# Rows of 32 tiles fetched one by one by SyncE in a graph-attention kernel

## The chip, the cores and the metric

The kernel runs on one core of a Trainium2 chip. The core has five engines with an instruction stream each: TensorE (PE), VectorE (DVE), ScalarE (ACT), GpSimd (POOL) and SyncE (SP); 16 DMA engines move data between DRAM and the on-chip memory. The metric is the device time of one execution in microseconds (us).

## The reference, cut to what matters

Graph attention over N = 12500 nodes of 128 features and E = 412500 edges (src, dst), then a layer norm of the residual:

```
q = (X @ Wq)[src];  k = (X @ Wk)[dst]          # 64 wide
e = tanh(q + k);    scores = e @ Wphi
scores = scores - max(scores)
w = exp(scores);    denom = segment_sum(w, src)
alpha = w / (denom[src] + 1e-9)
msg = alpha * ((X @ Wy_w + Wy_b)[dst] + e @ We)
x = layernorm(X + segment_sum(msg, src))
```

What matters here is `[dst]`: for every edge a row of a table, 64 numbers of k and 128 of x, has to come from DRAM, at an address that only the data tell.

## The kernel before

The first part, up to about 1150 us, builds `table` in DRAM (12501 rows of 192 floats, 768 bytes) and sorts the edges by blocks of 128 source nodes into a list in DRAM. The edges of the list lie in tiles of 128, one edge to a partition; four tiles (QUAD) are a step, four steps a chunk. Here 3288 tiles are used, 822 steps.

The main part is one pass over the steps, written out by hand for each engine, without a loop. For each step q:

- GpSimd (`gpsimd_steps`, L1292) gathers the rows: one indirect DMA per tile (L1308) takes 128 row numbers from a column of `gidx` and brings 128 rows of `table` into `slot[:, q % 9]`. Before it reuses a slot it waits for `totalled` of step q - 9.
- SyncE (`sync_steps`, L1277) runs once per chunk: it waits until the one-hots of the chunk two before are made (two buffers, LOB = 2), then loads the list of sources in their blocks, broadcast to all partitions (L1284), into `lob`.
- PE (`tensor_steps`, L1317) fetches q by one-hots (L1332, twelve matmuls per step, the operand's column taken from a register) and sums the weighted rows (L1344); the end of the sums of a step is `totalled`.
- DVE (`vector_steps`, L1382) makes the one-hots of a chunk from `lob` (L1380, at step 1 of the chunk before), adds q and k after `wait_for_rows` (L1238; the add is L1395), makes scores and adds the sums into their blocks (L1429). Once per chunk `load_blocks` loads sixteen numbers into registers ahead of L1429.
- ACT takes the tanh and makes the weighted one-hots.

Every eighth step up to q = 668 (q = 4, 12, ...; AHEAD_STEPS = 84) is "ahead": its rows were gathered by GpSimd during the sort (L1069) and stored by SyncE to `ahead_rows` in DRAM. GpSimd skips such a step in the main part; SyncE loads its 384 KB into the slot with one DMA (L1290), one chunk before it is due and after `totalled` says that the slot is free. From step 672 on all steps are gathered in the main part. 806 steps are in the straight part, the rest behind branches on the number of tiles used. `tile_of` (L1118) says which tile of the list a step works on. A last part of some 75 us computes the output.

Of the kernel before, what the change touches and what calls it, by code (L numbers as in the profile page):

```python
# [4 lines left out]
PARTS = 128  # L5
COLS = 64
UNIT = 16
QUAD = 4
# [3 lines left out]
QUADS_PER_CHUNK = CHUNK // QUAD  # L12
# [21 lines left out]
def gnn_program(nc, x, src, dst, Wq, Wk, Wphi, Wy_w, Wy_b, We, out):  # L34
    f32, i32, u32 = mybir.dt.float32, mybir.dt.int32, mybir.dt.uint32
# [3 lines left out]
    N, D = x.shape  # L39
# [7 lines left out]
    ROW = A + D  # L47
# [26 lines left out]
    AHEAD_EVERY, AHEAD_AT = 8, 4  # L74
    AHEAD_STEPS = 84
    AHEAD = AHEAD_STEPS * QUAD
    OPENING = 5
    AHEAD_BLOCKS = -(-((AHEAD_GROUPS * TPG * PARTS + NB * GAP) // PARTS) // PARTS)
    FIRST_ROW = NTS + AHEAD_BLOCKS * PARTS
    assert AHEAD_GROUPS * TPG <= EW and (AHEAD_GROUPS * TPG * PARTS - NB * (PARTS - 1)) // PARTS >= AHEAD + OPENING * QUAD  # L80
# [7 lines left out]
    table = nc.dram_tensor("table", (N + 1, ROW), f32).ap()  # L88
    slist = nc.dram_tensor("sorted_list", (LIST + 2 * AHEAD_BLOCKS * PARTS * PARTS, 1), i32).ap()
    assert AHEAD_BLOCKS * PARTS >= COLS  # L90
    ahead_rows = nc.dram_tensor("rows_gathered_ahead", (AHEAD_STEPS, PARTS, QUAD * ROW), f32).ap()
    lolist = nc.dram_tensor("src_in_block_list", (NTS, PARTS), bf16).ap()

    ctx = ExitStack()
# [4 lines left out]
    def sem(name):  # L99
        return ctx.enter_context(nc.semaphore(name))  # L100

    with ctx:  # L102
# [976 lines left out]
        gidx = sb(lists, "dst_rows", [PARTS, NTS], i32)  # L1079
        lo = sb(lists, "src_in_block", [PARTS, NTS], f32)  # L1080
        RING, LOB = 9, 2
        FIRST = 5
        SCORES, OHW = 3, 4
        STEP_ROWS = QUAD * PARTS
# [29 lines left out]
        def ahead(q):  # L1114

            return q % AHEAD_EVERY == AHEAD_AT and q // AHEAD_EVERY < AHEAD_STEPS

        def tile_of(q):  # L1118

            if ahead(q):  # L1120
                return q // AHEAD_EVERY * QUAD
            return AHEAD + (q - sum(ahead(k) for k in range(q))) * QUAD
# [72 lines left out]
        def tensor_lists(e):  # L1195
            e.wait_ge(rows_float_vector, 1)
            for n, i in enumerate(LOADS):
# [8 lines left out]
                for j in range(min(4, NR - i)):  # L1206
# [3 lines left out]
        gathered = [sem(f"gathered_{i}") for i in range(RING)]  # L1210
        lows_loaded = [sem(f"src_in_block_rows_loaded_{i}") for i in range(LOB)]
        ahead_loaded, sums_cleared = sem("rows_ahead_loaded"), sem("sums_cleared")
        distances_made, onehots_T_made = sem("src_distances_made"), sem("src_onehots_T_made")
        queried, added_qk, tanh_made = sem("queried"), sem("added_qk"), sem("tanh_made")
        times_phi, scored, scores_shifted, weighted = sem("times_phi"), sem("scored"), sem("scores_shifted"), sem("weighted")
# [2 lines left out]
        steps_over = {k: sem(f"steps_over_{k}") for k in ENGINES}  # L1218
        arrive = {k: sem(f"pass_over_{k}") for k in ENGINES if k != "sync"}
        leave = {k: sem(f"pass_next_{k}") for k in ENGINES if k != "sync"}  # L1220
        pass_sems = [*gathered, *lows_loaded, ahead_loaded, sums_cleared, distances_made, onehots_T_made, queried, added_qk, tanh_made,
                     times_phi, scored, scores_shifted, weighted, totalled, accumulated, row_max, core_max, shift_made, *steps_over.values()]
        QK, SM = bank[0:2], bank[3:8]
        KEYS_AFTER, SCORES_AFTER, SUMS_AFTER, ADDED_AFTER = 2, 3, 4, 6
# [2 lines left out]
        PART = 2  # L1227
        NPARTS = NTS // (PART * QUAD)
        SURE = min(NPARTS, -(-NT // (PART * QUAD)))
# [3 lines left out]

        def landed_upto(n):

            return sum(16 * QUAD * (not ahead(k)) for k in range(n % RING, n + 1, RING))

        def wait_for_rows(e, q):  # L1238
            if ahead(q):
                e.wait_ge(ahead_loaded, 16 * (q // AHEAD_EVERY + 1))  # L1240
            else:
                e.wait_ge(gathered[q % RING], landed_upto(q))
# [31 lines left out]
            part_of_pass(0, SURE * PART, SURE * PART)  # L1274
            more(SURE)

        def sync_steps(e, first, end, limit):  # L1277
            for q in range(-(-first // QUADS_PER_CHUNK) * QUADS_PER_CHUNK, min(end, limit), QUADS_PER_CHUNK):
                c = q // QUADS_PER_CHUNK
                if c >= LOB:  # L1280
                    e.wait_ge(onehots_T_made, c - LOB + 1)
                for q0, n in [(q, 1), (q + 1, QUADS_PER_CHUNK - 1)] if ahead(q) else [(q, QUADS_PER_CHUNK)]:
                    o, t = (q0 - q) * STEP_ROWS, tile_of(q0)
                    e.dma_start(lob[:, c % LOB, o:o + n * STEP_ROWS], lolist[t:t + n * QUAD, :].rearrange("(a t) e -> a (t e)", a=1)  # L1284
                                .to_broadcast([PARTS, n * STEP_ROWS])).then_inc(lows_loaded[c % LOB], 16)
                b = q - QUADS_PER_CHUNK
                if b >= 0 and ahead(b):
                    if b >= RING:
                        e.wait_ge(totalled, b - RING + 1)
                    e.dma_start(slot[:, b % RING, :, 0:ROW], ahead_rows[b // AHEAD_EVERY].rearrange("p (j d) -> p j d", d=ROW)).then_inc(ahead_loaded, 16)  # L1290

        def gpsimd_steps(e, first, end, limit):  # L1292
            for q in range(first, min(end, limit)):
                if ahead(q):
                    continue
                r = q % RING
                if tile_of(q) - AHEAD == OPENING * QUAD:
                    e.wait_ge(list_rows_made, 1)
                if q == FIRST:
                    e.wait_ge(lows_taken, 1)  # L1300
                if q >= RING:
                    e.wait_ge(totalled, q - RING + 1)
                if tile_of(q) >= HEAD * PARTS > tile_of(q) - QUAD:
                    e.wait_ge(list_rows_made, 2)
                for j in range(QUAD):
                    t = tile_of(q) + j
                    rows = opening_rows[:, t - AHEAD:t - AHEAD + 1] if t - AHEAD < OPENING * QUAD else gidx[:, t:t + 1]
                    e.indirect_dma_start(slot[:, r, j, 0:ROW], None, table,  # L1308
                                         bass.IndirectOffsetOnAxis(ap=rows.bitcast(u32), axis=0)).then_inc(gathered[r], 16)
# [133 lines left out]
        def pass_count(e, name):  # L1443
            reg = e.alloc_register(f"passes_{name}")
            e.reg_load(reg, passes[0:1, 0:1])
            used_reg = e.alloc_register(f"tiles_used_{name}")
            e.reg_load(used_reg, used[0:1, 0:1])
            return e.snap(reg, min_val=1, max_val=2), e.snap(used_reg, min_val=0, max_val=NTS)
# [170 lines left out]
        @block.sync  # L1619
        def _(e):  # L1620
            sync_early(e)
            fence(e, "sync", 1)
            sync_plan(e)
            fence(e, "sync", 2)
            sync_sort(e)
            fence(e, "sync", 3)
            sync_lists(e)
            fence(e, "sync", 4)
            rounds, used_tiles = pass_count(e, "sync")
            with e.Fori(0, rounds):  # L1630
                in_parts(e, lambda first, end, limit: sync_steps(e, first, end, limit), used_tiles, None)
                over(e, "sync")
                for s in arrive.values():
                    e.wait_ge(s, 1)
                for s in (*arrive.values(), *pass_sems):
                    e.sem_clear(s)
                for s in leave.values():
                    e.sem_inc(s, 1)
            sync_final(e)
# [102 lines left out]
```

## Time and profile before

| | |
|---|---|
| Median of 3 runs | 4981.25 us (4979.22 to 5002.22) |
| The profiled execution, its own time | 4969.34 us |
| Its span, first to last instruction | 4966.9 us |
| Mean granted clock of TensorE | 0.828 of full speed |
| Gathers of the main part (L1308) | 2932, 952 ns each |
| Ready steps loaded by SyncE (L1290) | 84, 384 KB each |
| Lists loaded by SyncE (L1284) | 290 issues |

The span is what the profiler saw of one execution; the medians are of other executions of the same program. PE, PEld (weight loads), DVE, ACT and POOL stand for the engines; SPq is SyncE's queue, whose rows are the issues of DMAs: their length is the time that SyncE was held by an issue, not that of the transfer. "<-issue" after idle time means that the engine waited for nothing that the profile shows; register and branch instructions are not shown. In the timeline neighbouring rows of one line are merged, with their number as x3; the time of a merged row then runs from the first start to the last end.

### The profile page before, as it was taken

Reading aid. Unit: us, or ns where it says so; the run is one execution under the profiler, and the core shown is the slowest. Engines: PE = TensorE matmul, PEld = TensorE weight load, DVE = VectorE, ACT = ScalarE, POOL = GpSimd, SP = SyncE. Lnnn points to the kernel's source line nnn. Section 1 sums busy time; section 2 is a strip of 40 time slices with the busy share of each in tenths; the row PEclk is TensorE's granted clock in tenths of the full one; section 3 lists DMA queues with packets and bytes.
Section 4 is the critical chain, followed back from the end, with each engine's and each line's share of the span. In section 5 each row is a group of like instructions: output and inputs, shape, how many; then the busy total and the mean of one; then the engine's idle time right before and its main releaser. Section 6 shows DMA issues by size and latency. Waiting matters only on the chain. (4 is left out here: it accounts for less than half of the span.)

```text
span 4966.9 us, 102082 instructions
## 1 busy us (share of the span) xinstructions
PE 4034.3 (81%) x25913; PEld 3137.2 (63%) x25913; DVE 3361.4 (68%) x8227; ACT 3625.4 (73%) x14080; POOL 3474.0 (70%) x3658
## 2 busy tenths in 40 slices
PE   8799999985878788878777878888888877777787
PEld 7555655554666666666666666666666666666667
DVE  7799999995666666666666666666666665555557
ACT  3699999995777777777777777777777766666665
POOL 0026777777777777777777777777777777777774
PEclk9899999996788887878778778788777777677768
DMA  3303333234444444444444444444444443333334
GB/s 100 79 5 57 96 97 100 91 105 142 119 121 119 122 121 119 122 119 122 119 125 116 121 120 122 120 122 119 122 118 122 119 121 109 105 105 105 105 101 121
DMA packets 395885, 545.24 MB, mean 110 GB/s; under 512 B 142733, under 2 KB 304559, under 8 KB 395071
## 3 DMA queue, kind: packets, MB, share of 16 engines
q0 software_dynamic: 165920, 325.81, 24.4%
q1 hardware_dynamic: 229406, 212.79, 13.7%
q8 instruction: 252, 4.13, 0.3%
q14 instruction: 307, 2.51, 0.2%
HBM read 489.18 MB, written 54.29 MB: 109 GB/s over the span
## 5 line engine op out<-in xcount | busy, mean ns | idle before, releaser
L1308 POOL DMA_INDIRECT gathered<-table,dst_rows x2932 | 2791.5, 952 | 895.0 <-issue 888.0
L1332 PE MATMUL bank<-q_parts,src_onehots_T 128*128 x9864 | 1284.1, 214 | 727.3 <-DVE gathered L1395 694.8
L1344 PE MATMUL bank<-gathered,weighted_onehots 128*128 128x193 f32 x6576 | 1781.4, 427 | 36.8 <-DVE block_sums L1429 34.1
L1332 PEld LDWEIGHTS bank<-q_parts,src_onehots_T 128*128 128x128 bf16 x9864 | 944.3, 101 | 1245.4 <-issue 994.8
L1429 DVE TENSOR_TENSOR block_sums<-block_sums,bank 128x193 f32 x3288 | 1166.4, 355 | 579.0 <-issue 213.9
L1344 PEld LDWEIGHTS bank<-gathered,weighted_onehots 128*128 128x128 f32 x6576 | 1435.3, 248 | 93.5 <-DVE block_sums L1429 77.2
L1365 ACT ACTIVATE weighted_onehots<-src_distances,score_less_shift 128x128 f32<-128x128 bf16 x3288 | 1050.1, 390 | 26.9
L1373 ACT ACTIVATE src_distances<-row_to,src_in_block 128x128 bf16<-128x128 f32 x3288 | 1037.5, 386 | 0.0
L1355 ACT ACTIVATE gathered<-gathered 128x256 f32<-128x256 f32 x822 | 343.4, 418 | 828.0 <-DVE gathered L1395 826.9
L1395 DVE TENSOR_TENSOR gathered<-bank,gathered 128x256 f32<-128x256 f32 x822 | 346.8, 422 | 857.2 <-DMA gathered<-table,dst_rows 851.9
L1006 ACT ACTIVATE places_past_far<-bank,stat 128x98 bf16<-128x98 f32 x2727 | 889.3, 785 | 9.2 <-PE bank L1031 7.0
L1006 ACT ACTIVATION_READ_ACCUMULATOR places_past_far<-bank,stat 128x1 f32 x2727 | 880.7, 651 | 0.0
L1054 POOL DMA_INDIRECT sorted_list<-sorted_groups,unit_destinations x248 | 272.0, 1097 | 284.6 <-DVE sorted_groups L969 209.6
L1359 ACT ACTIVATE score_less_shift<-scores,stat 128x4 f32<-128x4 f32 x822 | 243.0, 296 | 263.4 <-DVE scores L1407 259.4
L1031 PE MATMUL bank<-block_onehots,before_far 128*128 128x392 bf16 x806 | 409.6, 508 | 0.0
L1038 PE MATMUL bank<-col_records,row_onehots 128*128 128x128 f16 x3223 | 402.8, 298 | 5.3 <-DVE col_records L942 5.3
L1038 PEld LDWEIGHTS bank<-col_records,row_onehots 128*128 128x128 bf16 x3223 | 374.9, 117 | 45.9 <-issue 26.6
L1069 POOL DMA_INDIRECT rows_ahead<-table,dst_rows_ahead x336 | 325.1, 968 | 102.4 <-issue 101.5
L1407 DVE TENSOR_REDUCE scores<-e_times_phi 128x4 f32<-128x256 f32 x822 | 345.5, 420 | 28.6
L1030 PE MATMUL bank<-base_parts_flat,ones_in_rows_and 128*128 128x392 bf16 x806 | 283.0, 351 | 78.7 <-ACT places_past_far L1006 38.8
L1405 DVE TENSOR_TENSOR e_times_phi<-gathered,bank 128x256 f32<-128x256 f32 x822 | 337.6, 411 | 2.3 <-ACT gathered L1355 1.5
L937 DVE TENSOR_TENSOR row_onehots<-place_row,bank 128x3584 bf16<-128x3584 bf16 (+1 forms) x125 | 233.5, 1869 | 0.0
(240 smaller groups left out, 2268.1 us busy)
## 6 DMA issues: line engine op xcount, KB each, us to landing
src_in_block_rows<-src_in_block_list SPq DMA_DIRECT2D x122, 512.0 KB
gathered<-table,dst_rows POOLq DMA_INDIRECT x2932
rows_gathered_ahead<-rows_ahead SPq DMA_DIRECT2D x84, 384.0 KB
src_in_block_rows<-src_in_block_list SPq DMA_DIRECT2D x84, 384.0 KB
gathered<-rows_gathered_ahead SPq DMA_DIRECT2D x84, 384.0 KB
src_in_block_rows<-src_in_block_list SPq DMA_DIRECT2D x84, 128.0 KB
table<-in_x SPq DMA_DIRECT2D x4, 1562.5 KB
x_in<-in_x SPq DMA_DIRECT2D x24, 256.0 KB, 2.8
```

The lines of the kernel that those rows point to most:

```text
L1006: made = e.activation(past_far[:, k % 3, j, :], PL[b % len(PL)][:, j * NB:(j + 1) * NB], ACT.Relu, bias=NEAR, accum_out=pos[:, g % 2, t0 + ...
L1031: e.matmul(o, before_far[:, :], hot[:, g % 2, c, h0 // PB, :, 0:mt].rearrange("p b t -> p t b"), start=False, stop=True).then_inc(placed, 1)
L1038: made = e.matmul(O[:, 0:2 * COLS], hotr[:, k, t // PB, :, t % PB], recc[:, k, :, t // PB, :, t % PB], start=c + t == 0, stop=c * SORT_CHU ...
L1308: e.indirect_dma_start(slot[:, r, j, 0:ROW], None, table, bass.IndirectOffsetOnAxis(ap=rows.bitcast(u32), axis=0)).then_inc(gathered[r], 16)
L1332: made = e.matmul(QK[q % len(QK)][:, j * A:(j + 1) * A], ohT[:, c % 2, o:o + PARTS], q3[:, part_ * A:NB * 3 * A - (2 - part_) * A][:, bass ...
L1344: made = e.matmul(SM[h % len(SM)][:, o:o + SUMS], ohw[:, q % OHW, j, :], slot[:, r, j, A:SLOT], start=True, stop=True)
L1355: e.activation(slot[:, r, :, ROW:ROW + A], slot[:, r, :, ROW:ROW + A], ACT.Tanh).then_inc(tanh_made, 1)
L1365: made = e.activation(ohw[:, q % OHW, j, :], off[:, q % 2, j, :], ACT.Exp, bias=shifted[:, q % 3, j:j + 1], scale=-APART)
L1373: made = e.activation(off[:, q % 2, j, :], row1[:, :], ACT.Abs, bias=lo[:, t:t + 1], scale=-1.0)
L1395: e.tensor_tensor(slot[:, r, :, ROW:ROW + A], QK[q % len(QK)][:, 0:QUAD * A].rearrange("p (j f) -> p j f", f=A), slot[:, r, :, 0:A], ALU.a ...
L1407: e.tensor_reduce(score[:, c % SCORES, q % QUADS_PER_CHUNK * QUAD:(q % QUADS_PER_CHUNK + 1) * QUAD], ephi[:, :, :], AX.X, ALU.add).then_in ...
L1429: e.tensor_tensor(sums[:, bass.ds(b, SUMS)], sums[:, bass.ds(b, SUMS)], SM[(q * 2 + j // 2) % len(SM)][:, o:o + SUMS], ALU.add).then_inc(a ...
```

## The change

Eight more steps (FETCHED_STEPS), q = 676, 684, ... 732, get their rows from `ahead_rows`, which has eight more places. Their rows are not gathered by GpSimd but copied by SyncE during the main part: in each chunk from 1 on, after its other work, SyncE takes six partitions of a fetched step (ROWS_A_CHUNK). For each it loads four row numbers from `gidx` into registers and issues four DMAs, each of one row of 768 bytes from `table` to its place in `ahead_rows`, DRAM to DRAM: 24 rows per chunk, 1024 partitions in 171 chunks. At the first partition of a new step SyncE waits until all 512 rows of the step before have landed. GpSimd leaves these eight steps out; SyncE loads each with one DMA as it loads a step gathered ahead, after a wait for its rows; DVE waits for that load.

```diff
+    FETCHED_STEPS = 8
...
-    ahead_rows = nc.dram_tensor("rows_gathered_ahead", (AHEAD_STEPS, PARTS, QUAD * ROW), f32).ap()
+    ahead_rows = nc.dram_tensor("rows_gathered_ahead", (AHEAD_STEPS + FETCHED_STEPS, PARTS, QUAD * ROW), f32).ap()
...
+        def fetched(q):
+
+            return q % AHEAD_EVERY == AHEAD_AT and 0 <= q // AHEAD_EVERY - AHEAD_STEPS < FETCHED_STEPS
...
+        rows_fetched = [sem(f"rows_fetched_{i}") for i in range(2)]
+        fetched_upto = lambda s: 16 * STEP_ROWS * (s // 2 + 1)
+        ROWS_A_CHUNK = 6
...
-            return sum(16 * QUAD * (not ahead(k)) for k in range(n % RING, n + 1, RING))
+            return sum(16 * QUAD * (not ahead(k) and not fetched(k)) for k in range(n % RING, n + 1, RING))
 
         def wait_for_rows(e, q):
-            if ahead(q):
+            if ahead(q) or fetched(q):
                 e.wait_ge(ahead_loaded, 16 * (q // AHEAD_EVERY + 1))
...
+        def fetch_rows(e, regs, c):
+            for n in range((c - 1) * ROWS_A_CHUNK, min(c * ROWS_A_CHUNK, FETCHED_STEPS * PARTS)):
+                s, p_ = n // PARTS, n % PARTS
+                if s and p_ == 0:
+                    e.wait_ge(rows_fetched[(s - 1) % 2], fetched_upto(s - 1))
+                t = tile_of((AHEAD_STEPS + s) * AHEAD_EVERY + AHEAD_AT)
+                e.load(regs, gidx[p_:p_ + 1, t:t + QUAD])
+                for j in range(QUAD):
+                    row = e.snap(regs[j], min_val=0, max_val=N)
+                    e.dma_start(ahead_rows[AHEAD_STEPS + s][p_:p_ + 1, j * ROW:(j + 1) * ROW], table[bass.ds(row, 1), :]).then_inc(rows_fetched[s % 2], 16)
...
                 b = q - QUADS_PER_CHUNK
-                if b >= 0 and ahead(b):
+                if b >= 0 and (ahead(b) or fetched(b)):
+                    if fetched(b):
+                        s = b // AHEAD_EVERY - AHEAD_STEPS
+                        e.wait_ge(rows_fetched[s % 2], fetched_upto(s))
                     if b >= RING:
                         e.wait_ge(totalled, b - RING + 1)
                     e.dma_start(slot[:, b % RING, :, 0:ROW], ahead_rows[b // AHEAD_EVERY].rearrange("p (j d) -> p j d", d=ROW)).then_inc(ahead_loaded, 16)
+                if c:
+                    fetch_rows(e, regs, c)
...
             for q in range(first, min(end, limit)):
-                if ahead(q):
+                if ahead(q) or fetched(q):
                     continue
```

## Rows read from the trace of the kernel before

**Rows 1.** The page, busy time of each engine and share of the span

```profile
PE 4034.3 (81%) x25913; PEld 3137.2 (63%) x25913; DVE 3361.4 (68%) x8227; ACT 3625.4 (73%) x14080; POOL 3474.0 (70%) x3658
```

**Rows 2.** Busy time by stretch: PE, PEld, DVE, ACT, POOL, clock, DMA share, GB/s

```profile
1180.00:1200.00 20.00, 13.79 (x104) 11.78 (x105) 13.55 (x25) 16.44 (x43) 13.87 (x15) 0.56 0.61 187
...
1186.00:4180.00 2994.00, 2411.57 (x13678) 1943.22 (x13678) 1840.51 (x5111) 2135.18 (x6834) 2267.11 (x2381) 0.80 0.42 121
...
2000.00:2500.00 500.00, 401.37 (x2286) 322.07 (x2285) 307.76 (x856) 357.57 (x1145) 378.76 (x399) 0.81 0.42 121
...
4300.00:4500.00 200.00, 153.49 (x798) 123.30 (x797) 108.51 (x299) 126.06 (x400) 151.27 (x161) 0.74 0.36 106
```

**Rows 3.** Groups by line: the gather, busy, mean ns, idle before

```profile
L1308 POOL DMA_INDIRECT gathered<-table,dst_rows x2932 | 2791.5, 952 | 895.0 <-issue 888.0
```

**Rows 4.** Line L1308 alone: what GpSimd waited for, us and times

```profile
  PE bank L1344: 7.0, 17
```

**Rows 5.** Waits of SyncE's queue: us in total, times, longest

```profile
SPq L1284 <- DVE src_onehots_T L1380: 2657.8, 203, 31.4
SPq L1290 <- PE bank L1344: 814.3, 83, 11.0
```

**Rows 6.** Timeline of SyncE, about two chunks: start, us, line, what

```profile
2000.99 0.52 SPq L1290 DMA_DIRECT2D gathered<-rows_gathered_ahead  x1
2006.82 0.80 SPq L1284 DMA_DIRECT2D src_in_block_rows<-src_in_block_list  x2
2007.18 0.43 SPq L1284 DMA_DIRECT2D src_in_block_rows<-src_in_block_list  x1
...
2025.64 0.32 SPq L1284 DMA_DIRECT2D src_in_block_rows<-src_in_block_list  x1
```

**Rows 7.** Timeline of SyncE at the start of the program

```profile
4.85 0.58 SPq L222 DMA_DIRECT2D we_bias<-in_L_gnn_We  x1
5.47 0.44 SPq L223 DMA_DIRECT2D we_bias<-in_L_gnn_Wy_b  x1
5.95 0.34 SPq L224 DMA_DIRECT2D phi<-in_L_gnn_Wphi  x1
```

**Rows 8.** Timeline of PE: twelve matmuls and the first of the next line

```profile
2024.42 1.60 PE L1332 MATMUL bank<-q_parts,src_onehots_T 128*128 x12 [1.60 <-DVE gathered L1395]
2025.94 0.40 PE L1344 MATMUL bank<-gathered,weighted_onehots 128*128 128x193 f32 x1
```

**Rows 9.** Timeline of DVE where it loads sixteen numbers

```profile
2011.51 0.17 DVE L1410 TENSOR_REDUCE chunk_max<-scores 128x1 f32<-128x16 f32 x1
2012.87 0.36 DVE L1429 TENSOR_TENSOR block_sums<-block_sums,bank 128x193 f32 x1 [1.20 <-issue]
```

**Rows 10.** Timeline of DVE: the one-hots of two chunks that share a buffer

```profile
2005.99 0.80 DVE L1380 TENSOR_SCALAR src_onehots_T<-src_in_block_rows,partition_number_from 128x2048 bf16<-128x2048 bf16 x1
...
2040.00 0.75 DVE L1380 TENSOR_SCALAR src_onehots_T<-src_in_block_rows,partition_number_from 128x2048 bf16<-128x2048 bf16 x1
```

**Rows 11.** DMA issues: times, KB each, median us from issue to landing

```profile
x_in<-in_x SPq DMA_DIRECT2D x24, 256.0 KB, 2.8
...
src_in_block_list<-block_sums SPq DMA_DIRECT2D x1, 832.0 KB, 5.5
...
we_bias<-in_L_gnn_Wy_b SPq DMA_DIRECT2D x1, 0.5 KB
```

**Rows 12.** Timeline of DVE: the one-hots of chunks 2, 3 and 5

```profile
1193.46 0.93 DVE L1380 TENSOR_SCALAR src_onehots_T<-src_in_block_rows,partition_number_from 128x2048 bf16<-128x2048 bf16 x1
...
1206.57 0.75 DVE L1380 TENSOR_SCALAR src_onehots_T<-src_in_block_rows,partition_number_from 128x2048 bf16<-128x2048 bf16 x1
...
1233.80 0.86 DVE L1380 TENSOR_SCALAR src_onehots_T<-src_in_block_rows,partition_number_from 128x2048 bf16<-128x2048 bf16 x1
```

**Rows 13.** Timeline of GpSimd: a gather that waited for a slot

```profile
1197.37 0.94 POOL L1308 DMA_INDIRECT gathered<-table,dst_rows  x1 [2.17 <-PE bank L1344]
```

**Rows 14.** The page, DMA queues: packets, MB, share of 16 engines

```profile
q1 hardware_dynamic: 229406, 212.79, 13.7%
```

More of the change, by code:

```diff
@@ L1212, in gnn_program @@
         ahead_loaded, sums_cleared = sem("rows_ahead_loaded"), sem("sums_cleared")
+        rows_fetched = [sem(f"rows_fetched_{i}") for i in range(2)]
+        fetched_upto = lambda s: 16 * STEP_ROWS * (s // 2 + 1)
+        ROWS_A_CHUNK = 6
+        fetch_from = lambda s: 1 + -(-s * PARTS // ROWS_A_CHUNK)
+        assert all(fetch_from(s + 1) + 1 < ((AHEAD_STEPS + s) * AHEAD_EVERY + AHEAD_AT) // QUADS_PER_CHUNK for s in range(FETCHED_STEPS))
         distances_made, onehots_T_made = sem("src_distances_made"), sem("src_onehots_T_made")
@@ L1220, in gnn_program @@
         leave = {k: sem(f"pass_next_{k}") for k in ENGINES if k != "sync"}
-        pass_sems = [*gathered, *lows_loaded, ahead_loaded, sums_cleared, distances_made, onehots_T_made, queried, added_qk, tanh_made,
+        pass_sems = [*rows_fetched, *gathered, *lows_loaded, ahead_loaded, sums_cleared, distances_made, onehots_T_made, queried, added_qk, tanh_made,
                      times_phi, scored, scores_shifted, weighted, totalled, accumulated, row_max, core_max, shift_made, *steps_over.values()]
@@ L1275, in in_parts, with sync_steps @@
             more(SURE)
-        def sync_steps(e, first, end, limit):
+        assert SURE * PART > (AHEAD_STEPS + FETCHED_STEPS) * AHEAD_EVERY
+        def fetch_rows(e, regs, c):
[8 more added lines that the diff above has]
+                    e.dma_start(ahead_rows[AHEAD_STEPS + s][p_:p_ + 1, j * ROW:(j + 1) * ROW], table[bass.ds(row, 1), :]).then_inc(rows_fetched[s % 2], 16)
+        def sync_steps(e, regs, first, end, limit):
             for q in range(-(-first // QUADS_PER_CHUNK) * QUADS_PER_CHUNK, min(end, limit), QUADS_PER_CHUNK):
@@ L1629, in _ @@
             rounds, used_tiles = pass_count(e, "sync")
+            regs = [e.alloc_register(f"row_number{i}") for i in range(QUAD)]
             with e.Fori(0, rounds):
-                in_parts(e, lambda first, end, limit: sync_steps(e, first, end, limit), used_tiles, None)
+                in_parts(e, lambda first, end, limit: sync_steps(e, regs, first, end, limit), used_tiles, None)
                 over(e, "sync")
```

## The prediction

> **What bounds the kernel now.** I read the page's busy times first [rows 1]: no engine is busy for the whole span, so shares of the span settle nothing. Next, the table of stretches [rows 2]. A step is four tiles of 128 edges. Where one step in eight comes ready-made (2000 to 2500 us), GpSimd issues 399 gathers in 500 us, one every 1.253 us; in the last part, where all four tiles of every step are gathered (4300 to 4500 us), it issues 161 in 200 us, one every 1.242 us. The pitch is the same although PE, DVE and ACT are less busy in the second stretch, so those three are not what sets it. The row of the gather by line and its waits say why [rows 3, 4]: a gather is on record as 952 ns of work, and 888.0 of the 895.0 us of idle time before gathers are "issue", time in which GpSimd waited for nothing. For a slot to be freed it waited only 7.0 us in all, 17 times. So the 2932 gathers, one after another, set the pace of the main part: a step with four gathers takes 4 x 1.253 = 5.01 us, and eight steps with 28 gathers take 28 x 1.253 = 35.1 us.
>
> Then the engine that gets the new work. SyncE's waits [rows 5] are long: 2657.8 us for a buffer of the lists and 814.3 us for a slot. It is nearly free. Its issues in two chunks [rows 6] cost 0.32, 0.80 for two, and 0.52 us: 1.64 us per 35.1 us. So the question is whether 48 row copies and 12 loads of registers fit into the other 33.4 us.
>
> **What it removes.** 32 of the 2932 gathers. Each takes its full pitch off the engine that sets the pace: 32 x 1.253 = 40.1 us. Steps 676 to 732 then run like the ones before them, 35.1 us for eight instead of 40.1. That the other engines can follow at this pace is shown by the long stretch of [rows 2]: 2381 gathers in 2994 us, 1.257 us each, for the whole part with ready steps.
>
> **What it adds on SyncE.** In chunks 1 to 171, six groups, each one load of four row numbers and four copies of 768 bytes. The trace has no copy whose address comes from a register, and no load of a register on SyncE, so each is bounded.
>
> The copy: SyncE's issues that follow each other at once lie 0.36 us apart (2006.82 to 2007.18, [rows 6]), or 0.62 and 0.48 us (starts 4.85, 5.47, 5.95, [rows 7]); the middle one of the three moves half a kilobyte [rows 11], not far from a row. From it to the next is 0.48 us. Bounds 0.36 and 0.62; I take 0.48.
>
> The address: PE takes the column of each of its twelve matmuls from a register, and twelve with their weight loads take 2025.94 - 2024.42 = 1.52 us [rows 8], 0.127 us each with everything. A register step costs between nothing and 0.13; I take 0.06, since most of 0.127 must be the matmul.
>
> The load: once per chunk DVE loads sixteen numbers before its sums, and stands still for 1.20 us there [rows 9]. Four numbers cost nothing at least, and at most the whole gap if it does not depend on the count. I take a quarter, 0.30, the gap being for sixteen.
>
> A group is 4 x (0.48 + 0.06) + 0.30 = 2.46 us, a chunk 14.8 us, two chunks 12 x 2.46 + 1.64 = 31.2 us of the 35.1. It fits, with 3.9 us to spare. From below it is 12 x 1.44 + 1.64 = 18.9; from above, 4 x 0.75 + 1.20 = 4.2 a group, 52 us. The point that decides is a group of (35.1 - 1.64) / 12 = 2.78 us, and my value is only 0.32 below it.
>
> One rule of the Trainium skill speaks against the load's price. "Runtime: NRT & Kernel Launch", section Instruction fetch mechanics, puts a register load at some 200 ns per register; an estimate from it is 0.8 us for four, a group of 2.96 and 37.2 us for two chunks, which does not fit. The sixteen in 1.20 us of [rows 9] are 75 ns each, so the trace of another engine does not agree.
>
> **What is queued behind the copies.** SyncE works in order: behind the copies of chunk c stands the list for chunk c+1, behind every second one also the load of a ready step. A list is issued when the one-hots two chunks back are made (list at 2006.82 in [rows 6], one-hots at 2005.99 in [rows 10]) and is wanted two chunks later (2040.00), 34.0 us. Landing takes some 4 us, between the 2.8 us of 256 KB and the 5.5 us of 832 KB [rows 11]. So SyncE may be 29 us late at no cost. The alternation of 15 and 20 us chunks, the wait of 814.3 / 83 = 9.8 us for a slot, which then comes later anyway, and the seven waits for the rows of the step before to land (a few us each, [rows 11]) all vanish in that.
>
> The start has less cover. Before, chunks 2, 3 and 5 are wanted at 1193.46, 1206.57 and 1233.80 [rows 12]. With copies from about 1176.7 the list of chunk 2 goes out at 1191.5, of chunk 3 at 1207, of chunk 5 at 1238; with 4 us of landing they are 2, 4 and 8 us late. The engines behind are catching up with GpSimd there ((1233.80 - 1193.46) / 3 = 13.4 us a chunk against 35.1 / 2 = 17.5), so most of that is free. GpSimd meets its full ring once, 2.17 us at 1197.37 [rows 13], and this grows by about the first lateness. I take 3 us, bounds 0 and 8.
>
> The DMA engines are 0.42 busy [rows 2]. 4096 copies, each cut into as many pieces as it adds to its semaphore, 16, would be 65,536 packets; at the 13.7% x 16 x 4966.9 / 229406 = 47 ns of a packet of SyncE's queue [rows 14] that is 3.1 ms over 16 engines and 3000 us, 0.06 more. The gathers' pitch did not answer to 0.42 against 0.36, nor at 0.61 (15 gathers in 20 us between 1180 and 1200, with the 2.17 us wait in it [rows 2, 13]), so I add nothing. The eight more loads of ready steps (0.52 us each) fall after the copies, when SyncE is free.
>
> **Sum.** -40.1 + 3 = -37 us. The profiled execution took 4969.34 us (span 4966.9), so its like becomes 4932; the median of the runs shown is 4981.25, 12 us above, and becomes 4944. I predict 4944.
>
> **The rivals.**
> (a) SyncE becomes the bound. The place is the end of a chunk's copies; from a group of 2.78 us on SyncE falls behind, after 29 us of lateness DVE waits for its list, and then GpSimd for a slot. Each pair of chunks costs 12 x group + 1.64 - 35.1, 85.5 times, less 29 and less the 40 saved. At 2.86 us it breaks even, at 3.0 us it is 85.5 x 2.54 - 69 = +148, about 5130; at the whole gap of 1.20 for a load, a group of 3.36, +520, about 5500. For it: the margin is 13% of a group, from prices of other kinds of instruction. Against it: a row copy is as small as the issue I priced it by, and the next issue after a small one (5.95, 0.34 us) is short. Chance 0.33: 0.06 near break-even, 0.27 clearly slower. With the skill's 200 ns per register the same mechanism would give 85.5 x 2.1 - 69 = +110, about 5090; by [rows 9] I give that price 0.1, which is within the 0.33.
> (b) The gathers get dearer by the many small packets. At 1% more, 2900 x 0.0125 = 36 us, and the gain is gone: about 4980, no change. For it: the copies share the 16 engines for 3000 us. Against it: the pitch is the same at three levels of traffic [rows 2]. Chance 0.05, 0.03 of it within 0.5%.
> (c) The gathers removed were hidden anyway, so the time stays at 4981. Against it stands the 7.0 us in which GpSimd waited for anybody [rows 4]; chance 0.02.
>
> **How the numbers follow.** 0.5% is 25 us, about what a measurement of this kernel can tell from no change. The forecast has 0.60: all group costs below about 2.8 us end at -43 to -25, own range 4938 to 4956. Within 0.5%: 0.06 + 0.03 + 0.02 = 0.11. Slower: 0.27 + 0.02 = 0.29. The range must reach into (a), as far as a group of 3.0 us, and leaves out what lies above (0.16) and a little below: 4930 to 5130.
>
> **What would show it.** Right: 2900 rows of the gather at the same 0.95 us and 0.30 us; steps 676 to 732 at 35 us for eight; SyncE's wait for one-hots shrinks to a few us per pair of chunks; 24 copies in a chunk within 15 us, 0.54 us apart, with 0.3 us more at each fourth. Wrong: if the copies lie more than 0.62 us apart, or the gap at the fourth is near 1 us, SyncE has no wait left, DVE's one-hots wait for the list, and GpSimd waits for slots in the first 171 chunks. Then the time is read from SyncE's chunk, not from the gathers.

## The result, and the profile after

The changed kernel takes 5414.24 us in the median (5410.94 to 5418.85, 4 runs) beside 4988.05 us for the kernel before (4 runs): a ratio of 1.0855, 95% interval [1.0831, 1.0879]. It is 8.5% slower. I had predicted 4944, with a range up to 5130; rival (a), SyncE as the bound, is what happened, at a price above my range. The profiled execution took 5410.94 us (span 5408.9 against 4966.9, +442.0).

The page's first part and its DMA queue, to be read against [rows 1, 14]. Every engine is busy for about as long as before, or less, in a longer span, so none of those five became the bound. The queue of SyncE carries 135,296 packets more: 32 for each of the 4096 copies, 16 of 48 bytes and 16 of 4, and 528 for each of the eight more loads of ready steps.

```profile
PE 3993.4 (74%) x25913; PEld 3158.2 (58%) x25913; DVE 3336.4 (62%) x8227; ACT 3573.2 (66%) x14080; POOL 3445.6 (64%) x3626
...
q1 hardware_dynamic: 364702, 219.34, 15.3%
```

The table of stretches, as in [rows 2]. The first two lie in the part in which SyncE copies rows, the third behind it (the last copy goes out at 4657.6 us).

```profile
1186.00:4180.00 2994.00, 2053.38 (x11740) 1704.04 (x11739) 1562.53 (x4385) 1793.17 (x5871) 1950.79 (x2050) 0.71 0.45 105
...
2000.00:2500.00 500.00, 347.50 (x1988) 286.55 (x1986) 264.73 (x745) 302.65 (x991) 328.45 (x345) 0.71 0.44 104
...
4700.00:5000.00 300.00, 232.60 (x1321) 185.71 (x1321) 177.86 (x494) 206.78 (x661) 227.44 (x239) 0.82 0.41 114
```

Between 2000 and 2500 us GpSimd issues 345 gathers where it issued 399, one every 1.449 us instead of 1.253. Behind the copies it is back at 300 / 239 = 1.255 us. So the time was lost while SyncE copied, and only there.

The gather by line, beside [rows 3]; then the waits of three engines, beside [rows 4, 5] (us in total, times, longest).

```profile
L1336 POOL DMA_INDIRECT gathered<-table,dst_rows x2900 | 2763.4, 953 | 1366.2 <-issue 822.0 <-PE bank L1372 544.1
```

```profile
DVE src_onehots_T L1408 <- DMA src_in_block_rows<-src_in_block_list: 1140.9, 169, 8.8
...
POOL gathered L1336 <- PE bank L1372: 544.1, 203, 7.5
```

```profile
SPq L1307 <- DVE src_onehots_T L1408: 520.4, 32, 31.4
...
SPq L1315 <- PE bank L1372: 47.2, 5, 9.5
```

This is the chain in three readings. SyncE's wait for a free list buffer, 2657.8 us before, is 520.4 us in 32 waits, all of them later than 4600 us; its wait for a slot fell from 814.3 to 47.2. Between 1200 and 4600 us it waits for nothing but the landing of a step's rows, 9.6 us in the seven waits that I had forecast. DVE now waits 1140.9 us, in 169 chunks, for the list that SyncE issues late. And GpSimd waits 544.1 us for a slot (7.0 before), because the steps that hold the slots are finished late. GpSimd's own balance gives the whole loss: busy time 2763.4 - 2791.5 = -28.1, issue time 822.0 - 888.0 = -66.0, slots 544.1 - 7.0 = +537.1, together +443.0 of the span's +442.0.

SyncE's timeline over two chunks, beside [rows 6]. A row with x24 runs from the start of the first copy to the end of the last.

```profile
2011.56 0.57 SPq L1307 DMA_DIRECT2D src_in_block_rows<-src_in_block_list  x1
2012.18 0.59 SPq L1316 DMA_DIRECT2D gathered<-rows_gathered_ahead  x1
2013.31 18.66 SPq L1298 DMA_DIRECT2D rows_gathered_ahead<-table  x24
2032.03 1.05 SPq L1307 DMA_DIRECT2D src_in_block_rows<-src_in_block_list  x2
```

Twenty-four copies need 18.66 us with their loads, more than a whole chunk of 17.6. SyncE goes from copies to list to copies without a pause. The single instructions of a group, by line: count, then ns as smallest/median/largest. L1295 is the load of four numbers; L1297 and the MOVE make the address; the last is the copy.

```profile
L1295 SPq TENSOR_LOAD <-dst_rows x1024: 293/304/747, 1174.1 to 4655.1; - x171
```

```profile
L1297 SPq FUSED_REGOPS  x4096: 44/44/61, 1174.5 to 4657.5; - x196
```

```profile
L1298 SPq MOVE rows_gathered_ahead<-table x4096: 29/29/38, 1174.6 to 4657.6; - x196
L1298 SPq DMA_DIRECT2D rows_gathered_ahead<-table x4096: 492/492/1961, 1174.6 to 4657.6; - x196
```

From the start of one copy to the next in a group the median is 0.684 us (0.044 + 0.029 + 0.492 and three gaps of about 0.04). A group starts 3.07 us after the one before in the median, 3.18 on average. Last, DVE's one-hots, beside [rows 10]: they stand 19.56 and 20.63 us apart now, and each one waited for its list.

```profile
1997.29 0.75 DVE L1408 TENSOR_SCALAR src_onehots_T<-src_in_block_rows,partition_number_from 128x2048 bf16<-128x2048 bf16 x1 [7.62 <-DMA src_in_block_rows<-src_in_block_list]
...
2016.85 0.75 DVE L1408 TENSOR_SCALAR src_onehots_T<-src_in_block_rows,partition_number_from 128x2048 bf16<-128x2048 bf16 x1 [5.95 <-DMA src_in_block_rows<-src_in_block_list]
...
2037.48 0.75 DVE L1408 TENSOR_SCALAR src_onehots_T<-src_in_block_rows,partition_number_from 128x2048 bf16<-128x2048 bf16 x1 [6.93 <-DMA src_in_block_rows<-src_in_block_list]
```

Over chunks 20 to 150 the mean distance of the one-hots, which I call the chunk's pitch, is 20.43 us; before it was 17.60. 171 x 2.83 - 40 = +444 us is the span's +442.0.

### The profile page after: what moved, and what is told of

It is laid out like the page before. It is cut to its first block and busy times, and to the rows that moved or that the text cites. A ratio compares the mean times of both kernels' runs of the same rounds, so it can differ in the third digit from the quotient of the medians.

```text
span 5408.9 us, 115382 instructions
## 1 busy us (share of the span) xinstructions
PE 3993.4 (74%) x25913; PEld 3158.2 (58%) x25913; DVE 3336.4 (62%) x8227; ACT 3573.2 (66%) x14080; POOL 3445.6 (64%) x3626
## 5 line engine op out<-in xcount | busy, mean ns | idle before, releaser
L1336 POOL DMA_INDIRECT gathered<-table,dst_rows x2900 | 2763.4, 953 | 1366.2 <-issue 822.0
L1372 PE MATMUL bank<-gathered,weighted_onehots 128*128 128x193 f32 x6576 | 1917.4, 449 | 1088.4 <-DVE block_sums L1457 1085.4
L1372 PEld LDWEIGHTS bank<-gathered,weighted_onehots 128*128 128x128 f32 x6576 | 1517.9, 262 | 1176.7 <-DVE block_sums L1457 1155.2
L1360 PE MATMUL bank<-q_parts,src_onehots_T 128*128 x9864 | 1176.0, 217 | 162.3 <-DVE gathered L1423 131.3
L1360 PEld LDWEIGHTS bank<-q_parts,src_onehots_T 128*128 128x128 bf16 x9864 | 893.7, 104 | 582.8 <-issue 367.2
L1408 DVE TENSOR_SCALAR src_onehots_T<-src_in_block_rows,partition_number_from 128x2048 bf16<-128x2048 bf16 x206 | 158.5, 770 | 1147.9 <-DMA src_in_block_rows<-src_in_block_list 1140.9
```

The costliest lines, as they stand in the source:

```text
L1336: e.indirect_dma_start(slot[:, r, j, 0:ROW], None, table, bass.IndirectOffsetOnAxis(ap=rows.bitcast(u32), axis=0)).then_inc(gathered[r], 16)
L1360: made = e.matmul(QK[q % len(QK)][:, j * A:(j + 1) * A], ohT[:, c % 2, o:o + PARTS], q3[:, part_ * A:NB * 3 * A - (2 - part_) * A][:, bass ...
L1372: made = e.matmul(SM[h % len(SM)][:, o:o + SUMS], ohw[:, q % OHW, j, :], slot[:, r, j, A:SLOT], start=True, stop=True)
```

## The experiments

The leading theory, S: SyncE's instructions for a chunk take longer than the 17.6 us that GpSimd leaves, and nothing else matters. Its rivals: T, the traffic of the 4096 copies makes the gathers or the lists slow; later, that each copy is dear because it is cut into 16 pieces (P), because its address comes from a register (R), or because it ends in DRAM (D). The pitches below are all taken over chunks 20 to 150.

**The same copies without loads and registers.** Each copy reads a fixed row of the table, so the eight steps get other rows than the data name; their number, size, destination and order stay.

```diff
-                e.load(regs, gidx[p_:p_ + 1, t:t + QUAD])
...
-                    row = e.snap(regs[j], min_val=0, max_val=N)
-                    e.dma_start(ahead_rows[...], table[bass.ds(row, 1), :])...
+                    row = (QUAD * n + j) * 3 % N
+                    e.dma_start(ahead_rows[...], table[row:row + 1, :])...
```

> Left out: the 4096 copies take rows at fixed addresses in place of those the data name, with no register loaded or computed; number, size and traffic of the copies stay. Theory S (SyncE's issue time per chunk sets the pace): a copy costs its 0.492 us and a gap of some 0.05, so a chunk is 24 x 0.545 + about 1.4 = 14.5 us, under the 17.5 us of the gathers; no wait on the lists is left and the time is that of the forecast, about 4950 (4935 to 4965). Theory T (the traffic of 65,536 small pieces delays gathers and lists): nothing is taken from the traffic, so about 5410 as with the change.

Measured: 4949.24 us, ratio 0.9939 [0.9915, 0.9963]. SyncE's timeline and its copy by line:

```profile
1998.58 17.04 SPq L1297 DMA_DIRECT2D rows_gathered_ahead<-table  x24
2015.66 0.58 SPq L1306 DMA_DIRECT2D src_in_block_rows<-src_in_block_list  x1
2016.29 0.57 SPq L1315 DMA_DIRECT2D gathered<-rows_gathered_ahead  x1
2016.90 15.88 SPq L1297 DMA_DIRECT2D rows_gathered_ahead<-table  x24
```

```profile
L1297 SPq DMA_DIRECT2D rows_gathered_ahead<-table x4096: 467/590/2380, 1175.9 to 4158.4; - x196
```

All 4096 copies are there, and the kernel is faster than before: T falls as the cause of the loss. The pitch is 17.67 us; SyncE's work just fits. I had expected 0.545 us for a copy and no waits for lists; the bare copies start 0.632 us apart in the median, and DVE still waits 103.0 us for lists, 31 times. Loads and addresses brought the pitch to 20.43.

**One load for each chunk.** The six groups of a chunk use the numbers of its first load.

```diff
+                if n % ROWS_A_CHUNK == 0:
                     e.load(regs, gidx[p_:p_ + 1, t:t + QUAD])
```

> Left out: five of the six register loads of a chunk, so the copies take the rows of the first partition of the six. Theory S: a chunk loses 5 x (0.309 + about 0.07) = 1.9 us of its 20.4 and is 18.5; against 17.53 that is 1.0 x 171 = 171 us, less the 40 of the gathers and some 12 of slack, about 5105 (5060 to 5150). Theory T: as many copies, about 5410.

Measured: 5149.44 us, ratio 1.0319 [1.0281, 1.0357], inside the forecast; 24 copies take 16.23 us in the first chunk shown, 17.0 on average.

```profile
2010.00 16.23 SPq L1299 DMA_DIRECT2D rows_gathered_ahead<-table  x24
2026.29 0.57 SPq L1308 DMA_DIRECT2D src_in_block_rows<-src_in_block_list  x1
2026.90 1.05 SPq L1317 DMA_DIRECT2D gathered<-rows_gathered_ahead  x1
2028.83 13.53 SPq L1299 DMA_DIRECT2D rows_gathered_ahead<-table  x20
```

The pitch is 18.86 us, 1.57 less than the changed kernel's: five loads at 0.31. Then 171 x (18.86 - 17.60) - 40 = +175, and the span grew by 5144.7 - 4966.9 = 177.8. The time follows the sum of SyncE's instructions.

**SyncE kept busy without copies.** The kernel before, with 42 loads and register additions in chunks 1 to 171 and one copy at their end; GpSimd gathers all rows.

```diff
+            for n in range(LOADS_A_CHUNK):
+                e.load(regs[0:QUAD], gidx[n:n + 1, c * CHUNK:c * CHUNK + QUAD])
+                e.reg_alu(regs[QUAD], regs[QUAD], regs[0], ALU.add)
...
+            e.dma_start(ahead_rows[AHEAD_STEPS]..., table[bass.ds(row, 1), :]).then_inc(row_kept, 16)
```

> The kernel before, all gathers on GpSimd, with SyncE kept busy: 42 register loads, each added to a register, and one row copy in each of chunks 1 to 171. Theory S: 42 x 0.44 + 0.8 + 1.35 = 20.5 us a chunk, 171 x (20.5 - 17.53) less some 12 of slack = about +495, so about 5480 (5350 to 5550), with the lists late and GpSimd waiting for slots as with the change. Theory T: 171 copies are nothing, so the time of the kernel before, about 4985.

Measured: 5162.71 us, ratio 1.0347 [1.0313, 1.0381]. The size was missed: a load with its addition takes 0.39 us here and not 0.44, so the pitch is 18.75 and not 20.5. The mechanism was not: the same waits as in the changed kernel appear, with no row copied but one.

```profile
POOL gathered L1322 <- issue: 863.9, 2827, 3.0
DVE src_onehots_T L1394 <- DMA src_in_block_rows<-src_in_block_list: 860.3, 171, 7.4
...
POOL gathered L1322 <- PE bank L1358: 220.9, 125, 4.9
```

171 x (18.75 - 17.60) = +197. From the one-hots of chunk 1 to those of chunk 171 this execution took 3179.7 us against 2972.6 before, 207 more; the rest of the 213 by which the span grew lies ahead of the first copy, as its main part began 21 us later (first one-hots at 1205.65 against 1184.15 us). In the same kernel the granted clock is 0.73 of full speed between 2000 and 3000 us (0.81 before), like the 0.71 of the changed one, each a mean of stretches at 1.2 and at 2.4 GHz: it fell where PE waits more, almost without copies.

**Fewer rows in a chunk.** Five groups and six steps, or four groups and five steps.

```diff
-    FETCHED_STEPS = 8
+    FETCHED_STEPS = 6
...
-        ROWS_A_CHUNK = 6
+        ROWS_A_CHUNK = 5
```

> Five groups (20 rows) in a chunk in place of six, and six fetched steps in place of eight; nothing is left out. Theory S: a chunk is 20.4 - 3.18 = 17.2 us, just under 17.53, so SyncE keeps up and 24 gathers are saved, 30 us, less a few at the start: about 4960 (4945 to 4980), faster than before. Theory T: five sixths of the traffic, so about five sixths of the loss, 5340.

> Four groups (16 rows) in a chunk and five fetched steps; nothing is left out. Theory S: SyncE's chunk is 17.2 - 3.2 = 14 us, far under 17.55, and 20 gathers are saved, 25 us. If only the pace of SyncE mattered and the start cost 3 us as forecast: 4980 - 22 = 4958, less gain than five groups' steps would give (30). If the late lists of the first chunks cost what the trace with five groups shows (the one-hots of chunk 10 at 1338.3 against 1321.1 before), fewer copies there lose less, some 8 us: about 4963. Both are within the noise of each other, so the answer is read from the one-hots of chunk 10.

Measured: 4960.24 us, ratio 0.9947 [0.9928, 0.9966], and 4963.38 us, ratio 0.9981 [0.9967, 0.9995]. With five groups the pitch is 17.61 us, and GpSimd waits 15.5 us for slots instead of 544.1. Both beat the kernel before, the second by a hair. Five groups gained some 19 us of the 30 that 24 gathers are worth, four groups 15 of 25. With four groups the one-hots of chunk 10 stand 138.9 us after those of chunk 1, 3 us later than before (136.2), so there the start costs little; the missing part of the gain is lost later.

**Five groups, begun at chunk 10.** Is the rest lost at the start, where the engines still catch up with GpSimd?

```diff
-                if c:
+                if c >= FETCH_AT:
                     fetch_rows(e, regs, c)
```

> Five groups and six fetched steps as before, but the first copies in chunk 10 in place of chunk 1. Theory S with a costly start: with five groups from chunk 1 the one-hots of chunk 10 came 17 us late, and 12 of it were still missing at chunk 171; without that the whole 24 x 1.253 = 30 us is left: 4980 - 30 = 4950 (4944 to 4956), and the one-hots of chunk 10 stand at 1321 as before. If the start costs 3 us as forecast: no better than with the start at chunk 1, about 4960.

Measured: 4960.47 us, ratio 0.996 [0.9947, 0.9973], no better than with the start at chunk 1. With the early start the one-hots of chunk 10 come 16 us later after those of chunk 1 than before (152.2 us against 136.2); with the late one they do not (136.9). Yet from chunk 1 to chunk 171 both lost about the same: 2983.8 and 2986.0 us against 2972.6. So a dear start is not what holds back the rest, as I had thought.

**One piece instead of sixteen.** Copies of 191 of a row's 192 floats; the last float is filled once at the start with other data. The records show 16 pieces of 48 bytes for each copy of the change, and one of 764 bytes here.

```diff
-e.dma_start(ahead_rows[AHEAD_STEPS + s][p_:p_ + 1, j * ROW:(j + 1) * ROW], table[bass.ds(row, 1), :])
+e.dma_start(ahead_rows[AHEAD_STEPS + s][p_:p_ + 1, j * ROW:(j + 1) * ROW - 1], table[bass.ds(row, 1), 0:ROW - 1])
```

> The change with 191 of the 192 floats of each row copied (the last is filled once at the start with other data), a prime number, so that a copy should be one piece of 764 bytes in place of 16 of 48. Theory P (an issue is paid by its pieces): the issue falls well under 0.49 us, the chunk under 17.5 us, and the time to about 4950. Theory Q (an issue has a price of its own, whatever it moves): 0.49 us and 20.4 us a chunk as with the change, about 5414. If adding the rest of the count to the semaphore costs SyncE time, the issue is longer than 0.49 and the time is above 5414.

Measured: 6132.46 us, ratio 1.2317 [1.2299, 1.2335]. P falls: a copy in one piece holds SyncE longer. A longer issue and a time above 5414 us are what the last sentence of the forecast gives; that the count of the semaphore is the reason does not follow from this run.

```profile
L1300 SPq DMA_DIRECT2D rows_gathered_ahead<-table x4096: 537/560/758, 1179.0 to 5386.3; - x196
```

```profile
L1297 SPq TENSOR_LOAD <-dst_rows x1024: 317/816/1010, 1178.5 to 5383.0; - x171
```

The copies of a group start 0.76 us apart, and the load behind four of them takes 0.816 us instead of 0.304. The pitch is 24.67 us; 171 x 7.07 - 40 = +1169, measured +1166.8.

**Rows to on-chip memory, fixed addresses.** The kernel before, plus 24 copies in a chunk from fixed rows of the table into an on-chip buffer that nobody reads.

```diff
+            for j in range(ROWS_A_CHUNK):
+                row = (c * ROWS_A_CHUNK + j) * 3 % N
+                e.dma_start(kept[j:j + 1, c % 2, :], table[row:row + 1, :]).then_inc(row_kept[c % 2], 16)
```

> The kernel before, all gathers on GpSimd, and in each of chunks 1 to 171 SyncE also copies 24 rows of the table from fixed addresses into a scratch tile on the chip, where nobody reads them. It measures the issue of a small copy by itself. If the forecast's price holds for any small copy to the chip (0.48 us from issue to issue, as at the start of the program), the copies lie 0.48 apart; if a small copy that follows a small copy costs what the fixed-row run showed, 0.63, the destination in DRAM is not the cause. Either way a chunk of SyncE stays under 17.55 us (13 or 16.6), so the time is that of the kernel before, or up to 15 us above it if the copies' traffic stretches the gathers as in the runs with copies (chunks of 17.61 to 17.71 us against 17.60).

Measured: 4978.08 us, ratio 0.9988 [0.9972, 1.0004]. Twenty-four copies take 7.26 us; their starts are 0.295 us apart, well below both prices that I had named, 0.48 and 0.63.

```profile
L1287 SPq DMA_DIRECT2D rows_kept<-table x4104: 214/252/512, 1196.8 to 4144.5; - x196
```

```profile
2022.26 7.26 SPq L1287 DMA_DIRECT2D rows_kept<-table  x24
2029.56 0.86 SPq L1296 DMA_DIRECT2D src_in_block_rows<-src_in_block_list  x2
2031.21 7.03 SPq L1287 DMA_DIRECT2D rows_kept<-table  x24
```

**Loads alone, lightly.** As in the busy kernel above, but with 30 loads in a chunk, and beside it the kernel before a second time, to see how far two of its traces differ.

```diff
-        LOADS_A_CHUNK, LAST_CHUNK = 42, 171
+        LOADS_A_CHUNK, LAST_CHUNK = 30, 171
```

> The kernel before with 30 register loads and one copy per chunk on SyncE in place of 42 loads. Theory S: 18.75 - 12 x 0.41 = 13.8 us a chunk, under 17.55, so the time is that of the kernel before, 4980 (4970 to 4995): SyncE's work costs nothing below the point that decides. If a busy SyncE alone slowed the gathers, the chunks would be longer than 17.60 us with almost no copies.

> The kernel before unchanged, for a second trace of it. Chunks of 17.60 us again, and gathers at 1.257 us between chunks 20 and 150, would make the 17.61 to 17.71 of the runs with copies a real stretch; a second trace at 17.65 or more would make them noise.

Measured: 4976.24 us, ratio 1.0 [0.9982, 1.0018]: 5130 loads cost nothing while they fit.

```profile
L1283 SPq TENSOR_LOAD <-dst_rows x5130: 292/302/388, 1178.8 to 4137.4; - x198
```

The second trace of the kernel before has a pitch of 17.61 us (17.60 in the first) and 2974.0 us from chunk 1 to chunk 171 (2972.6). What the kernels with four and with five groups (2981.8, 2983.8 and 2986.0) and the fixed-row kernel (2984.9) lose in that stretch, 9 to 13 us, is more than this difference.

**The change with its rows on chip.** The bare copies to on-chip memory differ from the change's in three things at once: destination, register, pieces. Here the row numbers come from registers again. Each copy goes, in one piece, to a partition of an on-chip buffer for 128 rows (two of them); a full buffer is stored to DRAM with one DMA. A second kernel does the same with ten steps and eight groups.

```diff
+        kept = sb(lists, "rows_kept", [PARTS, 2, ROW], f32)
...
+                if b and n % BLOCK == STORE_AT:
+                    k = b - 1
+                    e.wait_ge(rows_fetched[k % 3], fetched_upto(k))
+                    rows = ahead_rows[AHEAD_STEPS + k // QUAD].rearrange("p (j d) -> (p j) d", d=ROW)
+                    e.dma_start(rows[k % QUAD * PARTS:(k % QUAD + 1) * PARTS, :], kept[:, k % 2, :]).then_inc(rows_fetched[k % 3], 16)
...
-                    e.dma_start(ahead_rows[AHEAD_STEPS + s][p_:p_ + 1, j * ROW:(j + 1) * ROW], table[bass.ds(row, 1), :])...
+                    at = n % BLOCK * QUAD + j
+                    e.dma_start(kept[at:at + 1, b % 2, :], table[bass.ds(row, 1), :]).then_inc(rows_fetched[b % 3], 16)
```

> The 32 tiles of the change, 24 rows in a chunk, with row numbers from registers as in the change, but each row is copied into an on-chip buffer of 128 rows (two of them), and a full buffer is stored to DRAM with one DMA; steps 676 to 732 are loaded from there as before. Theory D: what makes the change's copy dear is that its destination lies in DRAM. Fixed-address copies to on-chip memory lay 0.295 us apart, and a register address added 0.05 net between the fixed and the register form to DRAM (0.632 to 0.684); a group of four is then 4 x 0.35 to 0.42 + 0.35 = 1.75 to 2.0 us, a chunk of SyncE's work 11.5 to 13 us of the 17.6. The time falls by the 40 us of the gathers less at most the 12 us that the five-group version lost at the start: 4936 to 4950 if the kernel before gives 4977. Theory R: what makes it dear is an address from a register, wherever the row goes; copies stay 0.68 apart, the chunk is 20.4 us and the time about 5410.

> The same through the on-chip buffers, with 10 fetched steps (676 to 748) and eight groups, 32 rows, a chunk. Theory D: 8 groups of 1.75 to 2.0 us and about 0.8 us of other issues are 14.8 to 16.8 us a chunk and fit into 17.6; 40 gathers less, 50 us less 0 to 12 at the start: 4927 to 4939 if the kernel before gives 4977. Theory R: 8 groups of 3.18 us, 26.3 us a chunk, 160 chunks: 160 x 8.7 = 1390 us more, about 6320.

Measured: 4941.82 us, ratio 0.9928 [0.9903, 0.9954], the fastest version of this study, and 5305.49 us, ratio 1.0648 [1.0622, 1.0674]. Of the first kernel: SyncE's timeline, its copy and its load by line, and what GpSimd's gathers waited for.

```profile
2004.69 0.53 SPq L1329 DMA_DIRECT2D gathered<-rows_gathered_ahead  x1
2006.18 3.83 SPq L1310 DMA_DIRECT2D rows_kept<-table  x8
2010.07 0.36 SPq L1300 DMA_DIRECT2D rows_gathered_ahead<-rows_kept  x1
2011.14 8.44 SPq L1310 DMA_DIRECT2D rows_kept<-table  x16
```

```profile
L1310 SPq DMA_DIRECT2D rows_kept<-table x4096: 224/228/308, 1180.1 to 4147.6; - x196
```

```profile
L1306 SPq TENSOR_LOAD <-dst_rows x1024: 319/565/837, 1179.6 to 4145.6; - x171
```

```profile
L1349 POOL DMA_INDIRECT gathered<-table,dst_rows x2900 | 2768.0, 954 | 886.4 <-issue 876.2 <-PE bank L1385 10.2
```

R falls: with a register address the copy to on-chip memory holds SyncE for 0.228 us and the starts are 0.419 us apart, against 0.560 and 0.76 for a copy to DRAM that is also one piece and also takes its address from a register. In the copy only the destination (and four bytes) differs, so D stands, for rows that come from DRAM. It is not enough that an issue ends in DRAM: the store of a full buffer, from on-chip memory to DRAM, holds SyncE for 0.36 us (L1300 above). So what the runs show as dear is a small copy with both ends in DRAM; one from on-chip memory to DRAM was not run. GpSimd waits 10.2 us for slots, and 38 of the 40 us arrive.

The ten-step kernel missed its forecast, 4927 to 4939, for one price: I had put the load at 0.35 us with its gap, and behind one-piece copies it takes 0.565. A group is 2.29 us and not 1.75 to 2.0; eight of them are 18.3 us, more than 17.6 before the list is added. The copies lie 0.419 us apart in this kernel too, where SyncE goes from work to work without a pause, so their low price does not come from pauses.

```profile
2014.72 18.18 SPq L1310 DMA_DIRECT2D rows_kept<-table  x32
2032.95 0.36 SPq L1319 DMA_DIRECT2D src_in_block_rows<-src_in_block_list  x1
2033.37 0.53 SPq L1329 DMA_DIRECT2D gathered<-rows_gathered_ahead  x1
```

```profile
DVE src_onehots_T L1421 <- DMA src_in_block_rows<-src_in_block_list: 1002.5, 160, 8.4
```

The pitch is 19.94 us; 160 x 2.34 - 50 = +324, and the span grew by 331. That is rival (a) a second time, for the same reason: a price taken over from another neighbourhood.

## Why the prediction was wrong

**The step that failed is the price of the copy.** "From it to the next is 0.48 us. Bounds 0.36 and 0.62; I take 0.48." Measured: 0.632 us apart with fixed addresses, above even my upper bound, and 0.684 with the register instructions between. The rows behind the 0.48 [rows 6, 7] are issues that fill on-chip memory; the change copies from DRAM to DRAM. I looked for an issue of the same size, and it was the place of the two ends that counted: 768 bytes from DRAM to on-chip memory are issued 0.295 us apart, below my lower bound. Nothing points to a queue that fills up as the reason: the first copy of a chunk holds SyncE for 0.517 us in the median and the last for 0.492, and SyncE never waited more than 1.9 us for a step's last rows to land. None of the rows I had shown is a short copy from DRAM to DRAM, so the honest upper bound was open. Why a copy with both ends in DRAM is dear stays open.

**The address** was about right: 0.06 predicted, 0.052 net, although it is two instructions of 0.044 and 0.029 us with gaps; the copy's own record shrinks from 0.590 to 0.492 when they stand between. Between copies to on-chip memory they add 0.124 (0.295 to 0.419), where the record shrinks only from 0.252 to 0.228.

**The load** was right: 0.30 predicted, 0.304 measured. There is luck in it: the price came from another engine's load of sixteen, and behind one-piece copies the same load took 0.565 and 0.816 us. The Trainium skill, "Runtime: NRT & Kernel Launch", section Instruction fetch mechanics, puts a load at some 200 ns per register. The traces do not agree for these numbers, which lie in on-chip memory: they show 76 ns for each of four, and 204 each only behind the one-piece copies to DRAM.

**The group**, 2.46 us predicted, was 3.07 in the median and 3.18 on average, past the deciding point of 2.78. My 1.64 us for the other issues of two chunks was low too: behind the copies a list's issue takes 0.57 us instead of 0.32 to 0.43, and two chunks at the measured pitch, 40.86 us, less 12 x 3.18 leave 2.7 us for them. Together that is 40.9 us against 35.2.

**Rival (a)** was the right mechanism, with DVE waiting for its list and GpSimd for a slot as written, and it had 0.33. Its range ended at a group of 3.0 us because I had left out what lay above. By its own formula 3.18 us and 2.7 us of other issues give 85.5 x 5.76 - 69 = +424; measured +442. As the 2.7 was taken from the measured pitch, this tests only the 69.

**The 29 us of slack** were too many. The one-hots of chunk 171, the last with copies, stand 494.7 us later after those of chunk 1 than before (4649.49 - 1182.18 against 4157.39 - 1184.80). The span grew by 442.0, and 40.1 were saved: 494.7 - 442.0 - 40.1 = 13 us came back. The start, for which I allowed 3 us, bounds 0 and 8, cost 44 in the first ten chunks (1362.00 - 1182.18 against 1321.05 - 1184.80), 18 more than nine chunks at the later pitch; lateness is not free where the engines are still catching up.

**What was removed** was sized rightly: 2900 gathers at 953 ns, 1.255 us apart where nothing holds them, and 38 of the 40 us show when SyncE's work fits: with the rows on chip, the one-hots of chunks 168 to 188 span 358.0 us instead of 396.1.

**Traffic** cannot carry the loss: with all 4096 copies to DRAM at fixed addresses and a DMA share of 0.51 there are 792 gathers between 2000 and 3000 us, and 795 before at 0.42. But I had added nothing for it, and it is not nothing. I counted 16 packets for each copy and a share of 0.06; it was 32 packets and 0.09. And the gathers themselves get a little longer, as these rows show, of the kernel before and then of the fixed-row kernel (columns as in [rows 2]):

```profile
3000.00:4000.00 1000.00, 812.04 (x4542) 655.56 (x4542) 613.51 (x1706) 710.10 (x2271) 757.76 (x796) 0.79 0.42 120
...
3000.00:4000.00 1000.00, 790.97 (x4522) 639.01 (x4520) 609.13 (x1693) 705.96 (x2261) 759.25 (x791) 0.81 0.51 121
```

A gather takes 757.76 / 796 = 0.952 us in the first and 759.25 / 791 = 0.960 in the second. This is rival (b) at less than its 1%. Rival (c) falls with the fixed-row kernel.

The longer gathers are also most of what the kernels whose copies to DRAM fit lose between chunk 1 and chunk 171. Between the one-hots of chunk 40 and those of chunk 160 no gather of these kernels starts more than 0.35 us after the one before it ends, so GpSimd waits for nobody; yet a gather takes 0.958 us on average with four and five groups, and 0.960 with the late start and with the fixed rows, against 0.953 in both traces of the kernel before. Over some 1680 gathers that is 8 to 12 us. Four groups pay it too, with SyncE's work some 3 us short of the chunk, so a short margin is not needed. With on-chip copies a gather takes 0.952 us (fixed rows) and 0.956 (register addresses), with 30 loads 0.955. That goes with the traffic to DRAM as the cause; how much of it SyncE's other instructions bring was not separated.

## What to carry to other kernels

Price an issue by a row with the same size and the same kind of source and destination, and if the trace has none, leave the upper bound open: here the engine's whole budget hung on 0.2 us of one instruction issued 24 times a chunk. When work is moved to an idle engine, divide its period by the count first; a margin smaller than the spread of the price is a coin toss, and past the limit the loss is not the work that was moved but the overrun in every period, 171 times. If small pieces must be fetched one by one, collect them on chip and store them together.

## What the runs showed of the hardware

- A copy of a 768-byte row issued by SyncE costs it 0.295 us from start to start when it goes from DRAM to on-chip memory (one piece), 0.632 when it goes from DRAM to DRAM (16 pieces), with fixed addresses. In one piece and with an address from a register it is 0.419 and 0.76. A store of 96 KB from on-chip memory to DRAM held it for 0.36.
- The price of the next instruction depends on what stands ahead of it. The load of four numbers takes 0.302 us among loads and 0.304 behind copies in 16 pieces, 0.565 behind one-piece copies to on-chip memory and 0.816 behind one-piece copies to DRAM. The Trainium skill, "DMA: Bandwidth & Descriptors", section Why a DMA increments its semaphore by 16 and not by 1, says that the issuing engine itself writes the part of the count for which no DMA engine stands; a copy in one piece would leave it fifteen of sixteen. That goes with the longer load, but no run here separates it, and it cannot be all: both kinds of one-piece copy would leave the same fifteen, and the loads behind them differ.
- Register instructions between copies cost less than their own time when the copies end in DRAM: the pair of 0.044 and 0.029 us adds 0.052 us a copy, since the copies' own records shorten from 0.590 to 0.492. Between copies to on-chip memory it adds 0.124.
- Gathers on GpSimd get longer beside SyncE's copies from DRAM to DRAM: 0.953 us became 0.958 to 0.960, with nothing waited for.
